# Another order of work on ScalarE and VectorE in a fused attention and mixture-of-experts kernel

### What is the reference?

```python
def L0(x, null_kv, ...):                      # x: (4, 1024, 512)
    xn = ln(x, g_norm)
    q = (xn @ Wq).reshape(b, n, 16, 64).transpose(0, 2, 1, 3)
    k, v = split(xn @ Wkv)                    # 64 and 64 columns
    k, v = concat(null_k, k), concat(null_v, v)
    q, k = l2norm(q) * q_scale, l2norm(k) * k_scale
    sim = einsum('bhid,bjd->bhij', q, k) * 8.0 + bias   # bias: two layers of ln and silu
    attn = softmax(where(causal and mask, sim, neg))
    out = einsum('bhij,bjd->bhid', attn, v)
    return ln(out @ Wout, g_out)
def L1(x, g, ...):
    scores = softmax((x @ wt.T + g @ wg.T) / 2)
    top-2 of 8 experts, y = sum of weight * expert(x)
    return y + shared_expert(x)
x = x + L0(x, cond_64, ...)
x = x + L1(x, cond_64, ...)
```

### What does the change do?

Four things. The spreading copies of ScalarE (`rx0`, `rx1`) move to later places, behind the query copies where both stood together, and `norm` on VectorE, which reads them, moves with them. The first of a batch's three key copies (`kvc 0`) moves from the end of step 5 to its beginning, ahead of `xr 1` and `xn 4`. The key norms (`kn`) of the next batch leave step 9 and stand behind the first `aol` of the output part. In the setup, `wq_low` leaves the loop over the second layer's tiles and stands behind the copies of the turned hidden rows.

```diff
-ACT_D = {(0, "end"): (("den", -1),), (1, "pre"): (("rx0", -2),), (1, "mid"): (("r0", -1),), (1, "end"): (("rx1", -2), ("hi_o", 0)),
-         (2, "mid"): (("den", 0),), (2, "end"): (("hi_o", 1),), (3, "pre"): (("rx0", -1),), (3, "mid"): (("r0", 0),), (3, "end"): (("rx1", -1),),
-         (4, "mid"): (("rx0", 0),), (5, "mid"): (("rx1", 0),), (5, "end"): (("den", 1),), (6, "mid"): (("r0", 1),),
-         (7, "pre"): (("rx0", 1),), (7, "mid"): (("den", 2), ("rx1", 1)), (7, "end"): (("r0", 2),)}
+ACT_D = {(0, "end"): (("den", -1),), (1, "mid"): (("r0", -1),), (1, "end"): (("hi_o", 0), ("rx0", -2)),
+         (2, "mid"): (("den", 0),), (2, "end"): (("hi_o", 1), ("rx1", -2)), (3, "mid"): (("r0", 0),), (3, "end"): (("rx0", -1),),
+         (4, "mid"): (("rx1", -1),), (5, "mid"): (("rx0", 0),), (5, "end"): (("den", 1),), (6, "pre"): (("rx1", 0),),
+         (6, "mid"): (("r0", 1),), (7, "mid"): (("den", 2), ("rx0", 1)), (7, "end"): (("r0", 2),), (8, "mid"): (("rx1", 1),)}
 ACT_L = {(8, "mid"): (("rx0", 2),), (9, "pre"): (("rx1", 2),)}
...
-         (2, "end"): (("norm", -2), ("lo_o", 1)), (3, "end"): (("rr", 0),), (4, "pre"): (("norm", -1),), (5, "end"): (("ev", 1), ("norm", 0)),
-         (6, "end"): (("rr", 1),), (7, "pre"): (("ev", 2),), (8, "pre"): (("rr", 2), ("norm", 1))}
+         (2, "end"): (("lo_o", 1),), (3, "mid"): (("norm", -2),), (3, "end"): (("rr", 0),), (5, "pre"): (("norm", -1),), (5, "end"): (("ev", 1),),
+         (6, "end"): (("rr", 1),), (7, "pre"): (("ev", 2),), (7, "mid"): (("norm", 0),), (8, "pre"): (("rr", 2),), (9, "pre"): (("norm", 1),)}
...
-         (4, "mid"): (("xl", 2),), (4, "end"): (("xl", 3), ("xv", 1)), (5, "pre"): (("xr", 1), ("xn", 4)), (5, "mid"): (("xn", 5), ("xn", 6)),
-         (5, "end"): (("kvc", 0), ("xn", 7), ("xl", 4)), (6, "mid"): (("xl", 5),), (6, "end"): (("xl", 6),), (7, "pre"): (("xl", 7),),
-         (7, "end"): (("kvc", 1),), (8, "mid"): (("kvc", 2),), (9, "pre"): (("kred", 0),), (9, "end"): (("kn", 0),)}
+         (4, "mid"): (("xl", 2),), (4, "end"): (("xl", 3), ("xv", 1)), (5, "pre"): (("kvc", 0), ("xr", 1), ("xn", 4)), (5, "mid"): (("xn", 5), ("xn", 6)),
+         (5, "end"): (("xn", 7), ("xl", 4)), (6, "mid"): (("xl", 5),), (6, "end"): (("xl", 6),), (7, "pre"): (("xl", 7),),
+         (7, "end"): (("kvc", 1),), (8, "mid"): (("kvc", 2),), (9, "pre"): (("kred", 0),)}
...
-                if c == 6:
-                    for k in range(2):
-                        wq_low(k)
-                if c == 7:
-                    for k in range(2, KD):
-                        wq_low(k)
...
             for o in range(2, 4):
                 xl(0, o)
+            for k in range(2):
+                wq_low(k)
             for i in range(4, 8, 2):
                 hT_copy(1, i)
+            for k in range(2, KD):
+                wq_low(k)
             xr(0, 1)
...
                 windows(b, more)
                 aol(b, 0)
+                if more:
+                    kn(b + 1)
                 ev(8 * b + 7, 1)
                 aol(b, 1)
```

### Where does the old version spend its time?

How to read it: one execution, slowest core, us unless ns; L and a number is a source line. 1 busy time by engine, 2 the same in 40 slices (tenths; PEclk the granted TensorE clock), 3 DMA queues, 4 the chain that set the end, 5 groups by cost and what they waited for, 6 DMA issues and landing times.

```text
span 2164.2 us, 39428 instructions
## 1 busy us (share of the span) xinstructions
PE 2007.4 (93%) x14894; PEld 1345.1 (62%) x14895; DVE 1258.8 (58%) x2577; ACT 1030.0 (48%) x1932; POOL 153.7 (7%) x219
## 2 busy tenths in 40 slices
PE   4679998999998999998999998988989999999898
PEld 2466665786665786665786664767744444444676
DVE  7747777666777667777667777762322222222466
ACT  3326876536776536777536779311122222222111
POOL 0000000000000000000000000025400000000553
PEclk9779999999999999999999999989989999999999
DMA  5143111134111234111244111369732222222686
GB/s 174 60 147 108 36 60 60 63 124 145 36 57 60 65 127 145 33 54 60 74 136 133 32 49 60 112 243 385 281 116 93 91 87 92 92 87 87 205 267 209
DMA packets 149613, 245.82 MB, mean 114 GB/s; under 512 B 19392, under 2 KB 69184, under 8 KB 147408
## 3 DMA queue, kind: packets, MB, share of 16 engines
q1 hardware_dynamic: 127472, 196.41, 27.6%
q0 software_dynamic: 10240, 33.56, 4.5%
q10 hardware_dynamic: 11744, 13.67, 1.8%
HBM read 155.45 MB, written 88.15 MB: 113 GB/s over the span
## 4 chain that ended last, share of the span: by engine, by line
PE 75%; DVE 12%; ACT 5%; issue 4%; DMA 3%; POOL 0%; SPq 0%; ACTq 0%; DVEq 0%; POOLq 0%
PE psS L2032 11%; PE psV L882 9%; PE psS L852 8%; PE psQ L917 8%; PE psS L1017 6%; PE psT L2056 6%; PE psS L1975 5%; PE psV L894 4%; PE psV L1017 2%; PE psV L2020 1%; ACT E L575 1%; DVE E L1249 1%; PE psQ L973 1%; PE psT L936 1%; DMA xres<-x_rows 1%
## 5 line engine op out<-in xcount | busy, mean ns | idle before, releaser
L1249 DVE TENSOR_TENSOR E<-E,EB 128x1024 f32<-128x1024 f32 (+3 forms) x384 | 356.9, 954 | 146.6 <-ACT E L575 145.3
L575 ACT ACTIVATE E<-psS,negc 128x1024 f32<-128x1024 f32 (+1 forms) x320 | 326.5, 1025 | 79.0 <-PE psS L852 74.3
L882 PE MATMUL psV<-E,V 128*32 128x512 f32 (+3 forms) x3072 | 291.1, 497 | 1.9 <-DVE E L1249 1.8
L852 PE MATMUL psS<-QT,KT 64*128 64x512 f32 (+3 forms) x2304 | 264.1, 363 | 4.5 <-ACT E L575 4.3
L2032 PE MATMUL psS<-wgu,xeT 128*128 x576 | 259.1, 592 | 0.0
L852 PEld LDWEIGHTS psS<-QT,KT 64*128 64x128 f32 x2304 | 187.5, 188 | 59.1 <-issue 20.9
L597 ACT ACTIVATE rs<-den 32x256 f32<-32x256 f32 x512 | 211.5, 413 | 13.1 <-DVE den L1263 7.0
L917 PE MATMUL psQ<-Wst,xnTh 128*128 128x256 f32 x896 | 178.9, 298 | 3.7 <-issue 2.4
L2190 DVE TENSOR_TENSOR lh<-psS,lh 128x256 f32<-128x256 f32 x72 | 30.6, 425 | 242.8 <-ACT lh L1927 242.8
L2032 PEld LDWEIGHTS psS<-wgu,xeT 128*128 128x128 f32 x576 | 103.9, 190 | 103.4 <-issue 103.3
L894 PE MATMUL psV<-E,V 128*32 128x256 f32 (+3 forms) x3072 | 160.4, 326 | 0.0
(11 more groups left out here) (320 smaller groups left out, 3438.0 us busy)
## 6 DMA issues: line engine op xcount, KB each, us to landing
EB<-bias_rows SPq DMA_DIRECT2D x32, 1024.0 KB, 6.2
sorted_rows<-zero SPq DMA_DIRECT2D x4, 4608.0 KB, 22.7
xe<-sorted_rows SPq DMA_DIRECT2D x72, 256.0 KB, 2.7
expert_rows<-yo SPq DMA_DIRECT2D x72, 256.0 KB, 2.0
Wst<-wq_parts SPq DMA_DIRECT2D x16, 1024.0 KB, 8.4
xtok<-in_x SPq DMA_DIRECT2D x8, 1024.0 KB, 10.1
xt<-in_x SPq DMA_DIRECT2D x32, 256.0 KB, 3.0
x_rows<-y SPq DMA_DIRECT2D x32, 256.0 KB, 2.0
```

What stands on the lines that cost most here:

```text
L575: act.activation(E[:, F % 4, :, 0:w], psS[F % 2][:, :, 0:w], ACT.Exp, bias=sb["negc"][:]).then_inc(e["exp_made"], 1)
L852: ins = pe.matmul(psS[F % 2][:, h, at:at + w], KT[rows, ks, j * P:(j + 1) * P], QT[rows, n % 2, qs, q:q + w], start=(s == 0), stop=(s == 2))
L882: pe.matmul(psV[rows, 0, q - 512 * c:q - 512 * c + w], V3[:, j, QD * x:QD * (x + 1)], E[:, F % 4, h, at:at + w], start=False, stop=(f + 1 ...
L1249: ins = dve.tensor_tensor(E[:, F % 4, :, at:at + w], E[:, F % 4, :, at:at + w], EB[n % 2][:, :, q - P * j:q - P * j + w], ALU.mult)
```

### How fast was the old version?

| | before |
|---|---|
| time, median of three | 2160.92 us |
| time of the profiled execution | 2165.95 us |
| its span | 2164.2 us |
| mean granted TensorE clock | 0.968 |
| TensorE busy | 2007.4 us (93%) |
| VectorE busy | 1258.8 us (58%) |
| ScalarE busy | 1030.0 us (48%) |
| chain that ended last | PE 75%, DVE 12%, ACT 5%, issue 4%, DMA 3% |
| spreading copies L597 | 512 of 413 ns, 211.5 us |

### What happened to the run time?

Faster: a run takes 0.67% less time than it did.

The changed kernel takes 2147.79 us (median, 2146.2 to 2149.15) beside 2161.82 us for the kernel before. The ratio is 0.9933, with a 95% interval of 0.992 to 0.9946: faster by 0.67%, 14.0 us by the medians. The forecast was 2149.5 us.

The account below looks back on a forecast made before the run. TensorE, busy 93% of the span, was taken to bound the kernel, with gains only where it waits for VectorE or ScalarE. The terms 6.9 + 5 + 1.5 - 2 = 11.4 us gave 2149.5 us, range 2141 to 2160.

Parts of the forecast that it names:

- the key norms: Output part, first three batches: with the norms behind AOl, TensorE's 2.31 us wait goes three times, 6.9 us gained.
- the keys' copy: TensorE waits 6.5 us in three pieces for kvs; placing the copy straight behind its product gains 5 us.
- the setup: Wql products leave the chain to the second layer's gain (4.8 us) but return before xtok normalisation; only some 1.5 us gained.
- the spreading copies: Moved copies give query copies slightly earlier but put two before one exponential near each batch's end; 2 us lost.
- takes most of that away: Claim that the moved keys' copy removes most of TensorE's 6.5 us wait for kvs: 5 us.
- a little earlier: Claim that moving the spreading copies (1.7 us each, off TensorE's chain) gives query copies slightly sooner; no separate size.
- The strongest way to the other side: Bunched spreading copies delay exponentials 1.7 us in 16 head groups: 27 us against 13.4 gained, 2175 us; slower given 0.06.

### Why the total was right and two of its terms were not

The forecast added 6.9 us for the key norms, 5 us for the keys' copy and 1.5 us for the setup, and took off 2 us for the spreading copies: 11.4 us, where 14.0 us were measured. That the total came so near is in part luck. The norms were worth 4.7 us more in the traces than counted (11.6 us), because the forecast priced waits alone and the clock at nothing; the setup's 1.5 us did not come; and the spreading copies took and gave 10 us or more each, which happened to cancel.

**The main cause: the key norms behind the first output part, right in mechanism, too small in size.** The forecast read that VectorE made AOl only after the norms, that TensorE waited 2.31 us for it at three batch ends, and counted 6.9 us. With that move alone on the kernel before, the ratio was 0.9953 (0.9935 to 0.9971), 10 us by the ratio and 7.7 us by the medians; with that move alone undone, the time rose from 2147.79 to 2157.65 us, 9.9 of the 14.0 us. The missing size is the clock: in the kernel before, behind each of these waits, the granted TensorE clock fell to 0.50 and the next products started 0.43 us apart instead of 0.23 us. An output part took 60.34 us with the wait and 58.79 us without, so a wait of 2.31 us cost 3.86 us, three times 11.6 us. The Trainium skill, page "TensorE: Matmul & The Clock Gate", section "Wait — 56ns, not 53.3ns?", gives 426.7 and 215.7 ns from start to start for back-to-back products of 512 columns at the two clocks; the trace agrees with the slow figure (0.43 us), and here the fast one is 0.23 us.

**The keys' copy: right direction, size not settled.** The forecast counted 5 us of the 6.5 us that TensorE waited for it. With that copy alone put back in the changed kernel, the time rose to 2153.25 us, 5.5 us by the medians but with overlapping intervals; in the trace the three last groups of a batch grew by 3.2 us, of which 1.4 us is waiting and 1.7 us is clock that fell in one batch. The step that failed in part is "takes most of that away": TensorE then waited for the next thing in VectorE's order, the low half of the turned inputs (xnTl), 1.5 us per batch instead of 0.4.

**The setup: the gain did not come.** The forecast saw that the Wql products, VectorE's low halves of the query weights, left the chain to the bias network's second layer and came back ahead of the xtok normalisation, and still counted 1.5 us. TensorE's wait for the layer did shrink from 11.5 to 7.0 us. But then it waited 3.5 us for xtok, began the head product behind that wait 0.8 us earlier than before, and took 9.47 us for it instead of 7.04 us, at a clock of 0.50 to begin with: again the clock was left out. The first null row came at 151.99 us instead of 151.29 us, which is no difference beside a scatter of 1 to 2 us between traces of the same setup. With the four products behind the normalisation, where VectorE had stood idle for 9.3 us, it came at 147.74 us: the order on VectorE was the cause, not the work.

**The spreading copies: 2 us lost was close, for the wrong reason.** The forecast put the loss on two spreading copies before one exponential near a batch's end. The move in fact gave and took in different groups (a batch is four groups of four heads; the first three make queries, the last prepares the next batch). With the copies put back to their old places everywhere, the time was 2145.77 us, not resolved from 2147.79 us. With the new places kept in each batch's last group alone, it was 2134.68 us, 13.1 us below the changed kernel by the medians and 10 us by the ratios to the kernel before. So the new places cost 10 to 13 us in the twelve groups that make queries, and gain about 11 us (2145.77 less 2134.68 us) in the last groups; in the traces these are 10.4 us and 14.4 us. The cost: ScalarE did 1.69 us of spreading ahead of the square that the query norm needs, and TensorE's waits for the normed queries `qn` and for the null factors rose from 4.3 to 18.5 us; a query group went from 58.88 to 59.97 us. The gain: ScalarE made the high part of the turned query before, not behind, the spreading, so VectorE was no longer late with the copy that TensorE's value product needs. In the second batch that was 2.5 us of waiting and 3.4 us of clock, which stayed at 1.00 where it had fallen to 0.67. That a query copy comes "a little earlier" was read, but its worth was not sought in TensorE's waits at the start of the value products (L872, 7.0 us before, 2.1 us after).

**The strongest way to the other side** was that the spreading copies delay exponentials in all 16 groups of heads, 1.7 us each, and cost 27 us. A delay did come, but by another path and in twelve groups only: TensorE's waits for exponentials hardly changed (4.3 us before, 5.3 us after), while the late squares and null factors made the query groups 0.6 to 1.1 us longer each, and the last groups gained.

**What stays open.** What the keys' copy is worth isn't settled, because whether the clock fell behind its wait changed from batch to batch. Why it does isn't shown either: the same code gave first groups of a batch 1.5 us apart (69.6, 71.1 and 72.6 us, at clocks of 1.00, 0.98 and 0.95). And the part behind the last batch's first output product, the same in all these kernels, took 799 to 810 us in single traces, so a difference of medians here carries a few microseconds that no edit made.

### What carries over to other kernels?

Price a wait of TensorE by what it waits plus what the clock takes afterwards, read from the next products' spacing: here 2.3 us of idleness cost 3.9 us at five of six places, and 2.3 us at the sixth. When side jobs are reordered on an engine, look for each place at which job stands next in TensorE's need: the spreading copies belonged behind the query copy in the last group but not ahead of the query square in the others, and one table for both hid a cost of 10 to 13 us behind a gain of about 11. Work taken off a chain has to be put where its engine is idle, not just further down.

### What did the runs show that I had not expected?

- The half clock came after 2.3 us of TensorE idleness at five of the six batch ends looked at with that wait (three before, two of three with the norms put back), and not at the sixth: output parts of 60.3 us and 58.79 us.
- Shorter waits cost clock too, but not each time. With the spreading copies back at their old places all three last groups had a wait of 1.7 us and, 26 to 27 us later, one of 2.1 us. The clock fell behind the longer one in all three, and around the shorter one in one of three (0.76 over four microseconds there, 1.00 in the other two). In the changed kernel, with 0.3 and 1.5 us at the same places, it fell at neither.
